# Where the maxima's scores and the linear scores stand in a slot of TensorE

**Profile.** How to read it: one execution, slowest core, us unless ns; L and a number is a source line. 1 busy time by engine, 2 the same in 40 slices (tenths; PEclk the granted TensorE clock), 3 DMA queues, 4 the chain that set the end, 5 groups by cost and what they waited for, 6 DMA issues and landing times.

```text
span 291.8 us, 8334 instructions
## 1 busy us (share of the span) xinstructions
PE 235.3 (81%) x3207; PEld 158.0 (54%) x3207; DVE 201.8 (69%) x874; ACT 157.7 (54%) x251; POOL 154.2 (53%) x203
## 2 busy tenths in 40 slices
PE   1698579988969976995998699499698749999875
PEld 1455367445636634763764465267366536578644
DVE  5969863589973685898374589948865995955330
ACT  5655324666745575674467477346646728722440
POOL 6051401588575767547777755757736728430350
PEclk9997975599978999997899999959979959999999
DMA  5974550042232014121301511240000220010111
GB/s 168 212 207 136 164 148 2 14 134 76 61 83 86 12 55 120 51 58 57 112 1 32 148 56 39 74 112 2 6 4 4 69 79 2 2 36 2 36 37 36
DMA packets 25408, 19.94 MB, mean 68 GB/s; under 512 B 3341, under 2 KB 25240, under 8 KB 25369
## 3 DMA queue, kind: packets, MB, share of 16 engines
q1 hardware_dynamic: 25344, 19.41, 24.2%
q10 hardware_dynamic: 24, 0.01, 0.0%
HBM read 3.29 MB, written 1.05 MB: 15 GB/s over the span
## 4 chain that ended last, share of the span: by engine, by line
PE 49%; DVE 33%; issue 8%; ACT 7%; DMA 0%; ACTq 0%; DVEq 0%
DVE masked_s L1322 10%; PE acc L631 5%; PE sc L611 5%; PE acc L471 5%; PE misc L346 4%; ACT pe_ring L1021 4%; PE acc L496 4%; PE sc L433 4%; PE sc L415 3%; PE misc L372 3%; PE sc L450 3%; PE acc L486 3%; ACT pl_ring L1028 2%; DVE xn_all L1227 2%; DVE v L1277 2%
## 5 line engine op out<-in xcount | busy, mean ns | idle before, releaser
L1322 DVE CUSTOM_DVE_ANT_0 masked_s<-sc,mask_band 128x192 bf16<-128x192 f32 x192 | 56.8, 351 | 30.1 <-PE sc L415 30.0
L1021 ACT ACTIVATE pe_ring<-sc 128x1024 f32<-128x1024 f32 x56 | 57.2, 1022 | 16.6 <-PE sc L433 16.2
L882 POOL TENSOR_SCALAR_AFFINE_SELECT pe_ring<-pe_ring 128x512 f32<-128x512 f32 x48 | 32.4, 675 | 50.3 <-ACT pe_ring L1021 50.3
L1028 ACT ACTIVATE pl_ring<-sc 128x1024 f32<-128x1024 f32 x32 | 32.8, 1025 | 15.5 <-PE sc L450 15.5
L890 POOL TENSOR_SCALAR_AFFINE_SELECT pl_ring<-pl_ring 128x1024 f32<-128x1024 f32 x32 | 35.2, 1099 | 8.6 <-ACT pl_ring L1028 8.5
L471 PE MATMUL acc<-pe_ring,v 128*32 128x128 f32 x896 | 38.5, 293 | 0.0
L884 POOL TENSOR_SCALAR_AFFINE_SELECT pe_ring<-pe_ring 128x512 f32<-128x512 f32 x48 | 32.0, 666 | 0.0
L433 PE MATMUL sc<-stack 64*128 64x128 bf16 x448 | 24.4, 234 | 4.3 <-DVE maxc L1322 4.2
L471 PEld LDWEIGHTS acc<-pe_ring,v 128*32 128x32 f32 x896 | 22.3, 114 | 9.1 <-issue 2.3
L433 PEld LDWEIGHTS sc<-stack 64*128 64x128 bf16 x448 | 14.0, 100 | 20.4 <-issue 16.5
L858 POOL CAST parts<-rest 128x512 bf16<-128x512 f32 x16 | 10.2, 637 | 24.2 <-DVE rest L1236 13.2
(11 more groups left out here) (195 smaller groups left out, 458.2 us busy)
## 6 DMA issues: line engine op xcount, KB each, us to landing
stack<-parts SPq DMA_DIRECT2D x96, 128.0 KB, 2.4
stack<-zeros SPq DMA_DIRECT2D x14, 128.0 KB, 3.4
rest<-L_attn_x SPq DMA_DIRECT2D x4, 256.0 KB, 3.8
out<-phi_q SPq DMA_DIRECT2D x4, 256.0 KB, 2.2
xn_all<-L_attn_x SPq DMA_DIRECT2D x3, 256.0 KB, 3.9
w<-L_attn_W SPq DMA_DIRECT2D x2, 256.0 KB
xn_all<-L_attn_x SPq DMA_DIRECT2D x4, 64.0 KB, 1.9
stack<-ones SPq DMA_DIRECT2D x2, 128.0 KB, 3.3
```

What stands on the lines that cost most here:

```text
L882: pool.affine_select(out=prev, in_=prev, pattern=[[0, 4], [-1, C]], compare_op=ALU.is_gt, fill=0.0, base=0, channel_multiplier=1)
L1021: nc.scalar.activation(dst, src, ACT.Exp).then_inc(sc_free(use), 1)
L1028: nc.scalar.activation(pl_ring[:, lt % RL, :], sc_of(use)[:, :], ACT.Copy).then_inc(sc_free(use), 1)
L1322: ins = nc.vector.tensor_tensor_reduce(out=masked_s[:, g % 2, o:o + w], in0=sc_of(use)[:, o:o + w], in1=mask, scale=1.0, scalar=2 * NEG, o ...
```

**Starting point.**

- time, median of 3 runs: 295.37 us (292.8 to 297.93)
- profiled execution, its own time: 293.54 us
- its span: 291.8 us
- TensorE matmuls busy: 235.3 us (81%)
- VectorE busy: 201.8 us (69%)
- ScalarE busy: 157.7 us (54%)
- GpSimd busy: 154.2 us (53%)
- mean granted TensorE clock: 0.906
- chain that ended last: PE 49%, DVE 33%, issue 8%, ACT 7%

**Reference program.**

```python
scores = einsum('bhnre,bhnse->bhnrs', qb, kc) / sqrt(E)   # window: this block of 128 and the one before
scores = where(mask, scores, -1e30)
out_a = einsum('bhnrs,bhnse->bhnre', softmax(scores), vc)
...
A = einsum('bhce,bhde->bhcd', qi, ki) * tril              # linear attention, chunk by chunk
num = einsum('bhce,bhef->bhcf', qi, S) + einsum('bhcd,bhdf->bhcf', A, vi)
o = num / (einsum('bhce,bhe->bhc', qi, z) + A.sum(-1) + 1e-6)
...
x1 = x + (out_a @ Wp + bp + o @ Wo_s + bo_s) @ Wo + bo
y = x1 + gelu(ln(x1) @ W1 + b1m) @ W2 + b2m
```

**Change tried.** In TensorE's slot the linear scores move from behind the two kinds of sums to a place right behind the window scores. The maxima's scores move from second place to a place behind the sums. The small pieces stay last. No other engine's program changes. The ring of two `sc` tiles is handed out in TensorE's order, so which use follows which changes too.

```diff
             for s in range(-LEAD, END + 1):
                 if 0 <= s < NTILE:
                     exp_scores(s)
-                if s + LEAD < NTILE:
-                    max_scores(s + LEAD)
+                for b in range(B):
+                    for t in range(NLIN):
+                        if s == b * NT + LIN_AT[t]:
+                            lin_scores(b, t)
                 if 0 <= s - LAG < NTILE:
                     window_out(s - LAG)
                 for b in range(B):
                     for t in range(NLIN):
                         if s == b * NT + LIN_AT[t] + LAG:
                             lin_out(b, t)
-                for b in range(B):
-                    for t in range(NLIN):
-                        if s == b * NT + LIN_AT[t]:
-                            lin_scores(b, t)
+                if s + LEAD < NTILE:
+                    max_scores(s + LEAD)
```

**Effect.** New time over old: 1.0516, so slower.

The changed kernel takes 309.3 us (median of 4 runs, 308.38 to 310.89), against 296.65 us for the kernel before beside it. The ratio is 1.0516, with a 95% interval of 1.0472 to 1.056: slower by about 5%, outside the range of 285 to 301 us. A ratio and its interval are taken over each kernel's fast executions alone, those within 1.5% of its fastest, so a ratio is not the quotient of the two medians, which here is 1.043.

What follows compares the result with a forecast made beforehand. No engine was taken as full: TensorE, VectorE and ScalarE hand on a ring of two score tiles. Waits of 14 us less 8 us new gave 6 us, about half on the last-ending chain: 292.4 us, between 285 and 301 us.

Steps and rivals of the forecast that it cites:

- Three waits go, up to 14.1 us: TensorE's stalls before window scores (4.3 us), maxima's scores (3.0 us) and linear scores (6.8 us) change; up to 14.1 us goes.
- About 8 us come back as linear scores waiting for maxima: TensorE's linear scores wait for VectorE's maxima of the slot before, 0.2 to 0.5 us in most of 32 slots.
- net gain of 6 us: At TensorE's waits on the score ring: 14 us removed less 8 us of new waits leaves 6 us.
- about half of the gain lay on the chain that ends last: Of the 6 us off TensorE's waits, about half shortens the chain that ends last: 3 us less time.
- Where VectorE is late anyway, neither order helps, since its work stays: At the linear scores' wait for maxima: VectorE late, as behind a 1.59 us step, gains nothing from either order.
- The way to the other side, 304 us: Maxima-to-linear-scores loop idles VectorE and TensorE, 0.4 us in 32 slots, 13 us partly hidden; slower by over 2%: 0.20.

**Why the prediction was wrong.**

The main cause of the slowdown is that the maxima's scores stand behind the sums. Moved there alone, with everything else as in the kernel before, they made the kernel 4.6% slower (309.54 against 296.57 us); the whole change is 5.2% slower. VectorE, which takes the maxima, idled 50.4 us for these scores in that run and 52.8 us after the change, against 30.0 us before. It then reached its later steps late, and TensorE waited for tiles that these steps free: in the slots its waits for VectorE before the small pieces (transposes and projections, which share a ring of two tiles of their own, `misc`) went from 19.2 to 29.0 us. The slots took 12.7 us more, of which 8.6 us were more idle time of TensorE and 4.1 us more busy time.

**Three waits go, up to 14.1 us.** The forecast took off all the idle time at the head of the score ring. The wait before the window scores did go (4.3 to 0.3 us), and the exponential no longer held up the linear scores. The wait before the maxima's scores stayed (3.0 to 4.1 us), since in a slot with linear scores they now reuse the tile of the exponential of their own slot; the forecast had looked only at what they no longer follow.

**About 8 us come back as linear scores waiting for maxima.** This was close in size: 9.0 us. But with the third wait still there the three sum to 13.4 us, so instead of a net gain of 6 us at the ring there was one of 0.7 us. The net was mis-sized, and that did not decide the result: it explains why the gain stayed out and not where 12.7 us went. That about half of the gain lay on the chain that ends last had no number behind it, and no run tells.

**Where VectorE is late anyway, neither order helps, since its work stays.** This is the step that failed. VectorE's work stayed, 57.0 against 56.8 us in the maxima, but its start did not: each slot's maxima can't begin before their scores, and these moved behind one or two sets of sums. The forecast counted what TensorE waits for at the ring of scores and put at nothing what it waits for elsewhere, at steps of VectorE that come after the maxima, in the same slot or the next. There 9.8 us were added, more than the 6 us of its net gain. One such step is a rest of the next sequence (what remains of a projection when its first bf16 part is taken off), 0.75 us long, which frees a tile of the small pieces' ring. In one slot TensorE's transpose waited 1.36 us for that rest before and 2.06 us after. With VectorE's rests put ahead of its maxima the changed kernel fell from 309.3 to 300.9 us, while the same edit to the kernel before changed nothing (ratio 0.9985). So 8.4 us hung on this one order of steps, and only with late maxima. The waits for the rests themselves were less than that: 5.0 us before, 7.0 us after the change and 1.4 us with the rests ahead. The remainder of the 8.4 us is not traced step by step.

**The way to the other side, 304 us.** This rival sum of the forecast named VectorE idling through the sums, but tied it to a loop from the maxima through the next linear scores in the ring of scores. With the linear scores put back behind the sums, and the maxima's scores left last, the wait of the linear scores for the maxima was 3.0 us and the kernel still took 308.65 us. The larger part of the loss stood before the small pieces.

**The clock.** It was not in the forecast. The granted clock in the profiled executions is 0.883 after and 0.906 before. In the slots the mean moves only from 0.89 to 0.88, but where a half-speed stretch falls matters. These are the fifth slots of the first three sequences, which follow right on the slots with the rests, in the kernel before and then in the changed one (length; busy us and instructions of PE, PEld, DVE, ACT and POOL; granted clock, DMA share, GB/s):

```profile
61.94:65.80 3.86, 3.09 (x47) 1.77 (x48) 2.89 (x18) 3.02 (x5) 3.76 (x5) 1.00 0.62 172
113.44:117.35 3.91, 3.08 (x48) 1.76 (x48) 1.20 (x8) 3.29 (x6) 2.68 (x5) 1.00 0.34 98
165.15:169.07 3.92, 3.09 (x49) 1.77 (x48) 1.20 (x8) 3.29 (x6) 2.69 (x5) 1.00 0.43 122
```

```profile
63.84:70.95 7.11, 4.45 (x47) 2.36 (x47) 4.87 (x20) 3.19 (x5) 6.86 (x9) 0.80 0.53 145
118.89:124.31 5.42, 5.06 (x48) 2.63 (x48) 1.20 (x8) 3.53 (x6) 3.45 (x5) 0.54 0.28 79
175.15:180.54 5.39, 4.50 (x47) 2.38 (x48) 1.20 (x8) 3.53 (x6) 3.44 (x5) 0.70 0.35 102
```

They take 17.9 instead of 11.7 us, and TensorE is busy 14.0 instead of 9.3 us for the same work. The projection in the third of them, before and after:

```profile
167.57 1.12 PE L346 MATMUL misc<-xT,w_cols 128*128 128x512 f32 x2
```

```profile
177.68 2.07 PE L346 MATMUL misc<-xT,w_cols 128*128 128x512 f32 x2
```

With the transposes behind it (0.60 and 1.06 us) it takes 1.4 us more. From 177.65 to 180.60 us the granted clock is 0.50, which is 1.2 GHz, where it was 1.00, 2.4 GHz, for the same work before (167.50 to 169.10 us). TensorE had idled 2.06 us before 174.63 us and 0.89 us before 177.24 us; in the kernel before these two waits were 1.36 and 0.83 us. The Trainium skill, "TensorE: Matmul & The Clock Gate", Part 1, says that the gate runs the array at half or full rate by how busy it has been recently; the clocks of 0.50 and 1.00 agree. So about half of the 12.7 us lies in these three slots, and the 4.1 us of more busy time, for the same work, are a third of it. That the longer waits brought the clock down is likely and not shown: the control, the kernel before with the rests first, has a clock of 0.81 and 0.69 in two of these three slots and no longer time.

What is open: with the rests first the changed kernel was still 2.2% slower than the kernel before (1.0157 to 1.0274). With the linear scores behind the sums as well it was 1.0% slower (0.9999 to 1.0204); the two intervals overlap, so how this remainder splits is not settled.

**What to carry to other kernels.**

When a producer moves later in one engine's slot, follow its consumer to the end of the consumer's own slot: everything behind it in that in-order program moves too, and the wait may return through another ring. Between a score tile and its next use, look for long work of the producing engine; it belongs behind the hand-over, where the other engine can run beside it, and a step that frees a tile belongs ahead of one that must wait for late data. Removing waits at the head of a ring is worth nothing if the order that removes them takes the overlap.

**What the runs showed of the hardware.**

Two tiny steps of VectorE, which split the maxima into two bf16 parts, are stretched several times over when GpSimd works beside them. VectorE, and GpSimd in the same stretch, in the changed kernel:

```profile
156.71 0.67 DVE L1335 TENSOR_SCALAR c_parts<-maxc 128x16 bf16<-128x16 f32 x1
157.41 1.20 DVE L1336 SCALAR_TENSOR_TENSOR c_parts<-maxc,c_parts 128x16 bf16<-128x16 f32 x1
```

```profile
156.25 1.10 POOL L890 TENSOR_SCALAR_AFFINE_SELECT pl_ring<-pl_ring 128x1024 f32<-128x1024 f32 x1
157.31 1.27 POOL L867 TENSOR_TENSOR x_all<-xn_all,b_mix 128x512 f32<-128x512 f32 x1
```

The median of either step in this kernel is 0.18 us. Each of the two ended with the GpSimd instruction that ran beside it, at about 157.4 and 158.6 us. It is not peculiar to the change: in the kernel before, where another GpSimd step of 0.63 us mostly stands beside it, the median of L1336 is 0.55 us. The Trainium skill, "GPSIMD Engine Reference", section "Specifications", says that GpSimd's interfaces to SBUF are shared with VectorE and that some VectorE instructions contend for them; the two rows fit that. A step that splits maxima, short as it is, can so hold VectorE up by over a microsecond (0.67 + 1.20 us against twice 0.18); the transpose behind it waited 0.21 us for it here. When it does so depends on where the slots of the two engines stand to each other.
